# A graph network of four blocks: setup order of the edge tables, and batch-norm statistics inside the first node loop

## What was changed

- Loads: the target numbers and the column of the preceding target (`before_c`) are issued first, with a semaphore of their own; VectorE waits for the other inputs only ahead of the split of the source numbers.
- Setup on VectorE: after the target count come the degrees, then the split of the sources, the inverse root degrees, the table of phase 0, the source indices, and then the masks, carries and positions.
- GIN phases: statistics are taken per half block of 448 nodes (28 pieces, the last one shorter) inside the first node loop, one block behind the sums, instead of 25 pieces of 500 after the loop.

```diff
+        EARLY = [(dst_i, dst_cols), (before_c, before)]
+        LOADS = [(x_cur[:], x_nodes), (src_i, src_cols), (edge_w, weight_cols), (first_b, first_row.partition_broadcast(P))]
...
+            for dst, source in EARLY:
+                sp.dma_start(dst, source).then_inc(early_in, 16)
             for dst, source in LOADS:
                 sp.dma_start(dst, source).then_inc(inputs_in, 16)
...
-            v.wait_ge(inputs_in, 16 * len(LOADS))
+            v.wait_ge(early_in, 16 * len(EARLY))
...
+            v.wait_ge(counted, 1)
+            step.up(ts(small[:, 0], ps_out[:, 0, 0:J], 1.0, None, ALU.add))
+            step.up(nc.vector.tensor_copy(deg_dst[:], ps_out[:, 0, 0:J]))
+            settle()
+            v.sem_inc(deg_ready, 1)
+            v.sem_inc(root_ready, 1)
+            v.wait_ge(inputs_in, 16 * len(LOADS))
             parts(src_i, src_lo, src_hi)
+            v.wait_ge(root_in, 1)
+            settle()
+            step.up(nc.vector.reciprocal(small[:, 7], dinv[:]))
+            settle()
+            step.up(nc.vector.tensor_copy(dinv[:], small[:, 7]))
+            settle()
...
+            with v.Fori(0, NC) as c:
+                make_table("scaled", bass.ds(c * (C * F), C * F), c)
             step.up(nc.vector.scalar_tensor_tensor(src_idx, src_lo, float(J), src_hi, ALU.mult, ALU.add))
+            settle()
+            for s in range(S):
+                nc.vector.tensor_copy(idx[:, s], src_idx[:, s * U:(s + 1) * U]).then_inc(idx_ready, 1)
...
             for s in range(S):
                 step.up(nc.vector.tensor_copy(mask_g[:, s], mask[:, s * U:(s + 1) * U]))
-                nc.vector.tensor_copy(idx[:, s], src_idx[:, s * U:(s + 1) * U]).then_inc(idx_ready, 1)
             v.sem_inc(summed, S)
...
-                if kind in AHEAD:
+                def take_statistics(c, last=False):
+
+                    v.wait_ge(hT_ready, c + (done + HT_EXTRA[k] + 1))
+                    v.sem_inc(v_go, 1)
+                    for b in range(2):
+                        n = BN_LAST if last and b else CW
+                        ins = nc.vector.bn_stats(stats[:, bass.ds(c * 12 + b * 6, 6)], big[0:F, bass.ds(c * (C * P) + b * CW, n)])
+                    if last:
+                        step.up(ins)
+
+                if kind == "gin":
+                    take_sums(0, 0, 0)
+                    with v.Fori(0, CTURNS - 1) as i:
+                        step.enter(i, 0)
+                        take_sums(i * 2 + 1, 1, i)
+                        take_statistics(i * 2)
+                        take_sums(i * 2 + 2, 0, i + 1)
+                        take_statistics(i * 2 + 1)
+                        step.leave(CTURNS - 1)
+                    take_sums(NC - 1, 1, CTURNS - 1)
+                    take_statistics(NC - 2)
+                    take_statistics(NC - 1, last=True)
+                elif kind in AHEAD:
...
-                v.wait_ge(hT_ready, NC * (TURNED.index(k) + 1) + HT_EXTRA[k])
-                for s in range(BN_PARTS):
-                    ins = nc.vector.bn_stats(stats[:, s * 6:(s + 1) * 6], big[0:F, s * BN_LEN:(s + 1) * BN_LEN])
-                step.up(ins)
```

More of the change, by code:

```diff
@@ L46 @@
 ZW = T * H // (G * len(ZERO_PHASES))
-BN_PARTS = 25
-BN_LEN = N // BN_PARTS
+BN_LAST = CW - (NPAD - N)
 LN_EPS = 1e-5
@@ L52 @@
 assert sum(PARTS) == U
-assert BN_PARTS * BN_LEN == N and BN_LEN <= 512
+assert 0 < BN_LAST <= CW <= 512
 assert NC * C == J and NC % 2 == 0 and G % S == 0 and S % 2 == 0 and G1 % 2 == 0 and G1 * U1 == T and PAD_NODE >= N
@@ L172, in gnn_program @@
         add_idx = sb("add_idx", [P, 2, U1], U32)
-        stats = sb("stats", [F, BN_PARTS * 6])
+        stats = sb("stats", [F, 2 * NC * 6])
         bn = sb("bn", [F, 8])
@@ L221, in gnn_program @@
             W[name] = (sb("w_" + name, shape), ap, kind)
-        inputs_in = sem("inputs_in")
+        early_in, inputs_in = sem("early_in"), sem("inputs_in")
         zero_in = sem("zero_in")
@@ L307, in gnn_program @@
         HT_EXTRA = {k: NC * max(0, k - 6) for k in TURNED}
-        LOADS = [(x_cur[:], x_nodes), (dst_i, dst_cols), (src_i, src_cols), (edge_w, weight_cols), (before_c, before),
-                 (first_b, first_row.partition_broadcast(P))]
+        EARLY = [(dst_i, dst_cols), (before_c, before)]
+        LOADS = [(x_cur[:], x_nodes), (src_i, src_cols), (edge_w, weight_cols), (first_b, first_row.partition_broadcast(P))]
         for name, (t, ap, kind) in W.items():
@@ L431, in _ @@
             sp.wait_ge(result_out, 16 * NC)
+            sp.wait_ge(early_in, 16 * len(EARLY))
             sp.wait_ge(inputs_in, 16 * len(LOADS))
@@ L1082, in _, with make_table @@
                     hot(hot_hi[:, h], dst_hi, bass.ds((i * 2 + h) * U, U), J).then_inc(hot_ready, 1)
-            parts(src_i, src_lo, src_hi)
+            v.wait_ge(counted, 1)
[4 more added lines that the diff above has]
+            v.sem_inc(root_ready, 1)
+            v.wait_ge(inputs_in, 16 * len(LOADS))
+            parts(src_i, src_lo, src_hi)
+            v.wait_ge(root_in, 1)
[4 more added lines that the diff above has]
+            settle()
+            def make_table(kind, chunk, c):
+                if kind == "scaled":
+                    tt(split(own[:, chunk]), split(x_cur[:, chunk]), per_node(dinv, c * C), ALU.mult).then_inc(own_ready, 1)
+                else:
+                    nc.vector.tensor_copy(own[:, chunk], x_cur[:, chunk]).then_inc(own_ready, 1)
+            with v.Fori(0, NC) as c:
+                make_table("scaled", bass.ds(c * (C * F), C * F), c)
             step.up(nc.vector.scalar_tensor_tensor(src_idx, src_lo, float(J), src_hi, ALU.mult, ALU.add))
+            settle()
+            for s in range(S):
+                nc.vector.tensor_copy(idx[:, s], src_idx[:, s * U:(s + 1) * U]).then_inc(idx_ready, 1)
+            step.up(nc.vector.tensor_copy(src_idx_pad[:, T:T + S * U], src_idx[:, 0:S * U]))
             step.up(nc.vector.scalar_tensor_tensor(first_idx, dst_lo[:, 0:1], float(J), dst_hi[:, 0:1], ALU.mult, ALU.add))
@@ L1088, in _ @@
             settle()
-            step.up(nc.vector.tensor_copy(src_idx_pad[:, T:T + S * U], src_idx[:, 0:S * U]))
             step.up(nc.vector.tensor_reduce(out_of_order[:, 0:1], col_f, AX.X, ALU.add))
@@ L1130, in _ @@
             step.up(ts(node_idx[:, 0:J], small[:, 4], float(ZERO_ROW), None, ALU.add))
-            v.wait_ge(root_in, 1)
             settle()
[L1134 to L1144, removed]
             CENTER_STEPS = 5
@@ L1314, in finish_nodes @@
                                 settle()
-                            take_sums(c, h, i, free=kind != "gin")
-                            if kind != "gin":
-                                finish(c, h)
+                            take_sums(c, h, i, free=True)
+                            finish(c, h)
                         step.leave(CTURNS)
@@ L1555, in _ @@
             for k in range(PHASES):
-                if k == 0:
-                    with v.Fori(0, NC) as c:
-                        make_table("scaled", bass.ds(c * (C * F), C * F), c)
                 if k == 6:
```

## The computation

```python
loop = jnp.arange(n)                       # GCN: self loops, symmetric scaling
dst = jnp.concatenate([edge_index[1], loop])
deg = segment_sum(ones, dst, n)
dinv = where(deg > 0, rsqrt(deg), 0)
out = segment_sum(h[src] * (dinv[src] * dinv[dst])[:, None], dst, n) + b
...
for i in range(3):                         # GIN: last three of the nine phases
    agg = segment_sum(x[src] * edge_atten, dst, n)
    h = (agg + x) @ W1[i] + b1[i]
    mu, var = mean(h, axis=0), var(h, axis=0)          # over the nodes
    h = relu((h - mu) * rsqrt(var + 1e-5) * gamma[i] + beta[i])
    x = relu(h @ W2[i] + b2[i])
```

## The kernel as it stood

| | |
|---|---|
| time, median of 3 (lowest to highest) | 24,924.99 us (24,920.88 to 24,926.54) |
| profiled execution, time and span | 24,898.43 us, 24,896.6 us |
| GpSimd busy | 18,456.2 us, 74% |
| VectorE busy | 8,993.4 us, 36% |
| TensorE matmul busy | 2,039.5 us, 8% |
| edge gathers (L469) | 14,112, 13,345.4 us busy, 946 ns each |
| DMA, mean over the span | 68 GB/s |

### One profiled run, no edit

How to read it: one execution, slowest core, us unless ns; L and a number is a source line. 1 busy time by engine, 2 the same in 40 slices (tenths; PEclk the granted TensorE clock), 3 DMA queues, 4 the chain that set the end, 5 groups by cost and what they waited for, 6 DMA issues and landing times. The chain is left out here.

```text
span 24896.6 us, 149884 instructions
## 1 busy us (share of the span) xinstructions
PE 2039.5 (8%) x9830; PEld 1634.6 (7%) x9830; DVE 8993.4 (36%) x32533; ACT 929.9 (4%) x1379; POOL 18456.2 (74%) x18343
## 2 busy tenths in 40 slices
PE   2002000000100021111111200100010010001001
PEld 2001000000100021111111200000010010001001
DVE  5333222222222356666666422222233323332333
ACT  0000000000000011111111000000000000000000
POOL 4777777777777778888888677777767767776775
PEclk9999999999999965555555555555555555555555
DMA  1111222222222144444444311111111111111111
GB/s 48 53 52 54 78 79 78 71 78 79 64 66 65 58 109 103 105 103 104 103 104 103 102 53 52 51 51 53 53 48 52 53 46 52 53 52 46 53 52 42
DMA packets 1126900, 1691.88 MB, mean 68 GB/s; under 512 B 388249, under 2 KB 607267, under 8 KB 1126672
## 3 DMA queue, kind: packets, MB, share of 16 engines
q0 software_dynamic: 763520, 710.75, 15.2%
q1 hardware_dynamic: 363328, 980.63, 10.5%
HBM read 842.35 MB, written 850.64 MB: 68 GB/s over the span
## 5 line engine op out<-in xcount | busy, mean ns | idle before, releaser
L469 POOL DMA_INDIRECT rows<-table,idx x14112 | 13345.4, 946 | 4884.9 <-issue 4657.1
L1192 DVE SCALAR_TENSOR_TENSOR rows<-rows,mask_g 128x64 f32<-128x64 f32 x14112 | 4018.6, 285 | 9231.5 <-DMA rows<-table,idx 7700.2
L524 POOL DMA_INDIRECT by_src<-big,add_idx x1568 | 2513.0, 1603 | 493.6 <-issue 471.8
L504 POOL DMA_INDIRECT rows<-table_s,idx x1568 | 1512.1, 964 | 478.4 <-issue 452.6
L1188 DVE TENSOR_TENSOR rows<-rows,edge_w 128x448 f32<-128x448 f32 (+1 forms) x1344 | 527.2, 392 | 3147.8 <-DMA rows<-table,idx 3123.1
L667 PE MATMUL ps_last<-rows,chain 128*128 128x64 f32 x18 | 6.2, 446 | 15922.2 <-DVEq L1205 15922.2
L493 POOL DMA_INDIRECT agg<-partial,nidx x882 | 862.1, 977 | 288.8 <-issue 245.5
L780 PE MATMUL ps_main<-big,own 128*128 128x128 f32 x3136 | 726.7, 426 | 4252.4 <-ACT big L920 4252.4
L667 PEld LDWEIGHTS ps_last<-rows,chain 128*128 128x128 f32 x18 | 4.5, 313 | 15923.7 <-DVEq L1205 15923.7
L780 PEld LDWEIGHTS ps_main<-big,own 128*128 128x128 f32 x3136 | 678.9, 328 | 4300.2 <-issue 4300.2
L834 ACT COPY carry_rows<-ps_last 128x64 f32<-128x64 f32 x9 | 1.9, 212 | 17926.3 <-PE ps_last L667 17926.3
(11 more groups left out here) (186 smaller groups left out, 4629.2 us busy)
## 6 DMA issues: line engine op xcount, KB each, us to landing
partial<-rows SPq DMA_DIRECT2D x1008, 448.0 KB, 2.7
rows<-table,idx POOLq DMA_INDIRECT x14112, 2.4
fill_t<-zeros SPq DMA_DIRECT2D x224, 448.0 KB, 3.7
big<-sorted_src_row SPq DMA_DIRECT2D x196, 512.0 KB
big<-fill_t SPq DMA_DIRECT2D x196, 512.0 KB
partial<-own SPq DMA_DIRECT2D x196, 512.0 KB, 2.8
table<-own SPq DMA_DIRECT2D x126, 224.0 KB, 1.9
by_src<-zeros SPq DMA_DIRECT2D x56, 448.0 KB, 3.7
```

The costliest lines, as they stand in the source:

```text
L469: pool.indirect_dma_start(out=rows[:, s, u * F:(u + 1) * F], out_offset=None, in_=table, in_offset=bass.IndirectOffsetOnAxis(ap=idx[:, s, ...
L504: pool.indirect_dma_start(out=rows_s[:, h, u * H:(u + 1) * H], out_offset=None, in_=table_s, in_offset=bass.IndirectOffsetOnAxis(ap=idx1[: ...
L524: pool.indirect_dma_start(out=by_src[u % K1], out_offset=bass.IndirectOffsetOnAxis(ap=add_idx[:, h, u:u + 1], axis=0), in_=merged[:, h, u ...
L1192: step.up(nc.vector.scalar_tensor_tensor(rows[:, s, u * F:(u + 1) * F], before, mask_g[:, s, u:u + 1], rows[:, s, u * F:(u + 1) * F], ALU. ...
```

## Timing with the edit

About level: a run takes 0.27% less time than it did.

The changed kernel takes 24,854.31 us (median of 10 runs, 24,846.28 to 24,863.15), against 24,921.47 us for the kernel before (median of 10, 24,918.47 to 24,926.80): 67.2 us less, ratio 0.9973 with a 95% interval of 0.9963 to 0.9982.

The account below looks back on a forecast made before the run. GpSimd's row gathers were taken to set the pace of nearly the whole kernel, with VectorE alone at the head and in the statistics. Savings of 22 + 9.5 + 40 = 72 us gave 24,853 us, range 24,832 to 24,880.

Parts of the forecast that it names:

- Early loads: Head of the kernel: VectorE waits only for target numbers and preceding column, starts near 6 us, not 28.43; about 22 us off.
- Table ahead of masks: Setup: table scaled right after the inverse root degrees, gather waits for the masks, starts near 263, not 272.5; 9.5 us sooner.
- Statistics: Last three phases: 28 pieces fit in the node loop, only 1.1 us stay of 14.60; 3 x 13.5 = 40 us off.
- The reason given for hiding them: Node loop: VectorE idles 8.34 us before each block's sum, so 28 statistics pieces of about 0.53 us each fit.
- Worth its full length: Head of the kernel: whatever shortens VectorE's chain up to GpSimd's first gather at 272.5 us counts in full.
- The way to slower, stretched gathers: Edge gathers: changed layout or VectorE's node-loop work adds 9 ns to each of 14,112, 127 us, ending at 24,980; slower 0.03.

## Looking back

### Why the prediction was right, and where it was off

The prediction was 24,853 us, from a sum of 72 us; measured are 24,854.31 us and 67.2 us. That the time came out within 1.3 us is in part luck: the sum was 4.8 us too large, but it was taken from 24,925 us, 3.5 us above the median of the ten runs of the kernel before. The cause of the gain is that two stretches in which VectorE worked while GpSimd had nothing to gather became shorter: the head of the kernel by 32 us up to the first gather (272.50 to 240.47), and three statistics passes by 13.4 us each (of 15.4 us for statistics and their joining 2.0 us stay). With the setup changed alone the kernel took 27.9 us less, with the statistics alone 41.3 us, which add up to 69.2 us.

- **Early loads, 22 us predicted.** The step was that the target numbers, first in the queue and with a wait of their own, would let VectorE start near 6 us. The compare started at 5.62 instead of 28.43 us, 22.8 us sooner. The target numbers landed 4.2 us after issue as first load; behind 3,136 KB of features it had been 11.6 us. The Trainium skill, "DMA: Bandwidth & Descriptors", under "Queues, rings and completion order", says that each DMA engine takes descriptors in the order of its ring; the trace agrees, as the features went from 10.2 to 13.1 us when they no longer came first.
- **Table ahead of masks, 9.5 us predicted.** With only the early loads the first gather started at 249.79 us, with the new order of setup as well at 240.41 us, 9.4 us sooner. The step that the masks would now end the wait held: GpSimd was released by the semaphore that VectorE raises behind them, at 240.47 us, while the table had been stored beside them, about 2.4 us before the last mask stood.
- **Statistics, 3 x 13.5 = 40 us predicted.** Of 14.60 us behind the last block 1.10 us stayed, and the joining of the 28 pieces took 0.90 us where that of 25 took 0.82: 14.60 + 0.82 - 1.10 - 0.90 are 13.4 us less, three times, 40 us; 41.3 us were timed with the statistics changed alone.
- **The reason given for hiding them was too short.** The prediction argued that VectorE idles 8.34 us before each block's sum, so 1.1 us of statistics fit. (8.34 us stood before the last block; over the 13 blocks behind the first the mean was 8.05 us.) Idle time was not enough: with each block's statistics right behind its own sum, in the same idle time, a turn (from one block's sum to the next) grew from 8.76 to 9.56 us and the kernel took only 36.0 us less than before. A block needs about 8.2 us from its sum through TensorE and ScalarE to `big`; with the statistics behind that, VectorE's own chain is longer than the 8.76 us that GpSimd's gathers give a block. With the next sum ahead of the statistics the gathers set the turn again. The lag of one block carries 28 to 31 us of the change's 67, and the prediction's argument has no such step.
- **"Worth its full length" is not shown to the last microsecond.** The terms were sized at 72 us in all and 67.2 were timed. The early loads moved the first gather by 22.7 us and the timed median by 18.5 us, the whole setup 32 us and 27.9. The 4 us may be lost later or may be noise: the intervals reach 22 us to either side, and from the end of the first phase's edge gathers to the end of the seventh's three executions with the same code took 18,090.4, 18,096.2 and 18,097.8 us. This stays open.
- **The way to slower, stretched gathers, did not come.** The trace of the changed kernel does show 17.1 us more of gather time than that of before (13,362.5 against 13,345.4 us), and its lead over that trace shrinks from 32.7 us at the end of the first phase's edge gathers to 4.9 us at the end of the seventh's. With loads and setup as before, and only the statistics changed, the gathers took 13,366.1 us: the quick gathers were those of the one profiled execution of before, which lay at least 14 us under each of the 43 timed runs of that kernel; five other traces, of the changed kernel and its parts, have 13,362.5 to 13,369.1 us.

### What to carry to other kernels

Where one engine sets the pace of nearly all the kernel, work that others do before its first instruction and between its stages counts, even if it is 0.3% of the time (here 27.9 us of a head start of 32 reached the end): look there for a wait that covers more than it needs (here for all weights, when two inputs were wanted) and for work that can go behind the first transfer. To hide a reduction in a loop, idle time on the engine is not enough: look at how long the value takes to get ready, and put the reduction behind the next block's work if that and the reduction together take longer than a turn. Before a trace is read for what a change cost elsewhere, put the profiled execution's time beside the timed runs.

### What the runs showed that was not expected

One profiled execution was 23 us shorter than the median of its kernel's ten timed runs (24,898.43 against 24,921.47 us), and spread this over its phases: the edge gathers of phases two, three and four ended 2,114.9, 2,107.2 and 2,121.3 us after those of the phase ahead, and with the same code in the kernel with only the statistics changed 2,118.4, 2,111.4 and 2,125.4 us. That is 0.2% on each of these three phases and 0.05 to 0.12% on the stretches from there to the end of the seventh phase's edge gathers, so no single wait; why is not shown. The 23 us are as large as a third of the effect studied here; a comparison of the traces before and after alone would have put them down to the change.

A load that goes first also gives a price for its size: 784 KB landed after 4.2 us. The Trainium skill, "DMA: Bandwidth & Descriptors", under "Anatomy of one DMA", fits a transfer issued by GpSimd with about 2.0 us of fixed cost and 436 GB/s for the bytes; by that page I estimate 3.8 us for these 802,816 bytes, and the trace, with SyncE issuing, agrees within 0.4 us.
